# Three reordered queues in a convolution and mixture-of-experts kernel, and a normalisation moved to ScalarE

**Profiler page.** One profiled execution on the slowest core, in us unless ns is written; L12 is line 12 of the kernel. 1 busy time (PEld: TensorE's weight loads), 2 busy tenths in 40 slices (PEclk: granted clock), 3 DMA queues, 4 the chain that ended last, 5 costly groups with the idle time before them and its releaser, 6 DMA issues. The chain is left out here.

```text
span 6706.6 us, 176323 instructions
## 1 busy us (share of the span) xinstructions
PE 5360.5 (80%) x61952; PEld 3728.2 (56%) x61953; DVE 4285.3 (64%) x8406; ACT 3661.3 (55%) x5995; POOL 4413.7 (66%) x3124
## 2 busy tenths in 40 slices
PE   2777877777777787788855555579999999999984
PEld 2666666666666666667755555434444444444444
DVE  6888888888888888877777777623333333333331
ACT  2666666666666666667755665534444444444431
POOL 3777777777777777789833333356666666666641
PEclk9999999999999999999966666689999999999997
DMA  6232323232222232222232222199999999999978
GB/s 136 80 88 80 89 78 90 78 90 83 84 82 86 80 89 78 77 67 71 77 117 99 98 98 94 72 211 214 213 214 215 216 215 216 218 217 217 213 146 332
DMA packets 1130400, 891.41 MB, mean 133 GB/s; under 512 B 848946, under 2 KB 915634, under 8 KB 1130292
## 3 DMA queue, kind: packets, MB, share of 16 engines
q1 hardware_dynamic: 1006368, 574.90, 31.3%
q0 software_dynamic: 122304, 314.64, 21.3%
q10 hardware_dynamic: 1620, 0.64, 0.1%
HBM read 382.47 MB, written 440.40 MB: 123 GB/s over the span
## 5 line engine op out<-in xcount | busy, mean ns | idle before, releaser
L247 POOL TENSOR_TENSOR z<-z_leaky,z 128x1242 f16<-128x1242 f32 x512 | 1263.4, 2468 | 626.1 <-ACT z L306 626.1
L306 ACT ACTIVATE z<-z_leaky 128x1242 f16<-128x1242 f32 x512 | 634.6, 1239 | 1053.4 <-DVE z_leaky L404 1043.2
L1353 POOL DMA_INDIRECT tokens<-e_y,e_scatter_ids x512 | 803.4, 1569 | 501.2 <-ACT e_y L1399 384.1
L442 PE MATMUL z_ps<-c_up_cols_hi,v_hi 128*128 128x138 f16 (+1 forms) x5120 | 940.6, 229 | 0.0
L442 PE MATMUL z_ps<-c_up_cols_lo,v_hi 128*128 128x138 f16 (+1 forms) x5120 | 927.9, 223 | 0.0
L442 PE MATMUL z_ps<-c_up_cols_hi,v_lo 128*128 128x138 f16 (+1 forms) x5120 | 927.7, 224 | 0.0
L429 DVE SCALAR_TENSOR_TENSOR z_leaky<-z_ps,z_relu 128x828 f32<-128x828 f32 (+1 forms) x1024 | 770.6, 794 | 44.9 <-ACT z_relu L328 42.5
L1454 PE MATMUL e_h_ps<-e_xt_hi,e_w_hi 128*128 128x512 f16 x2048 | 776.9, 379 | 16.7 <-DMA e_xt_lo<-e_rows 16.7
L1454 PE MATMUL e_h_ps<-e_xt_lo,e_w_hi 128*128 128x512 f16 x2048 | 776.9, 379 | 0.0
L1454 PE MATMUL e_h_ps<-e_xt_hi,e_w_lo 128*128 128x512 f16 x2048 | 776.7, 379 | 0.0
L442 PE MATMUL w_ps<-c_down_main_hi,z 128*128 128x64 f16 x8192 | 447.3, 194 | 396.6 <-DVE w_lo L420 381.4
(11 more groups left out here) (227 smaller groups left out, 16021.4 us busy)
## 6 DMA issues: line engine op xcount, KB each, us to landing
e_w_f<-w_dram SPq DMA_DIRECT2D x192, 512.0 KB, 4.9
normed_rows<-zeros SPq DMA_DIRECT2D x132, 576.0 KB, 4.8
tokens<-zeros SPq DMA_DIRECT2D x132, 512.0 KB, 4.7
x_ring<-x_dram SPq DMA_DIRECT2D x128, 512.0 KB, 4.1
out_dram<-out_sb SPq DMA_DIRECT2D x512, 128.0 KB, 2.0
normed_rows<-r_rows SPq DMA_DIRECT2D x28, 1152.0 KB, 4.3
r_xs<-out_dram SPq DMA_DIRECT2D x31, 1024.0 KB, 5.2
tokens<-r_xt SPq DMA_DIRECT2D x28, 1024.0 KB, 6.5
```

What stands on the lines that cost most here:

```text
L247: pool.tensor_tensor(ZD[1][:, o].rearrange("p a b -> p (a b)"), zk[:, o], ZD[0][:, o].rearrange("p a b -> p (a b)"), ALU.subtract).then_in ...
L306: act.activation(ZD[0][:, o].rearrange("p a b -> p (a b)"), zk[:, o], ACT.Copy).then_inc(s_zh, 1)
L442: return pe.matmul(dst, a, b, start=first, stop=False, skip_group_check=True)
L1353: pool.indirect_dma_start(xtok, bass.IndirectOffsetOnAxis(ap=scatter_ids[:, s, t:t + 1], axis=0), yb[:, s, t], None, compute_op=ALU.add).t ...
```

**Old kernel.**

| stretch (us from the start) | PE | DVE | ACT | POOL | granted clock of TensorE |
|---|---|---|---|---|---|
| 500 to 3000 (convolution) | 1975.97 | 2075.97 | 1611.31 | 1948.09 | 0.99 |
| 3300 to 4150 (end of the convolution, then routing) | 499.84 | 630.06 | 492.88 | 335.03 | 0.70 |
| 4150 to 6600 (experts, last stage) | 2259.07 | 947.67 | 1059.89 | 1517.62 | 0.95 |
| whole span, 6706.6 | 5360.5 | 4285.3 | 3661.3 | 4413.7 | |

**Task.**

```python
# x: (8, 512, 64, 64) f32
x = x + conv(_ln_c(x))            # layer norm over channels, then:
#   conv: 2x upsampling by a separable 12-tap filter, + bias, leaky relu (0.2) * sqrt(2),
#         clip to +-256, separable 12-tap filter, 2x downsampling
t = _to_tokens(x)                 # 32768 tokens of 512
t = t + moe(_ln_t(t))             # layer norm over a token's 512 values
x = _from_tokens(t, x)

def _gate(x2, gate_w, gate_b):    # 64 experts in 8 groups
    scores = jax.nn.sigmoid(x2 @ gate_w.T)
    s = (scores + gate_b).reshape(T, G, E // G)
    group_scores = jax.lax.top_k(s, 2)[0].sum(-1)
    top_groups = jax.lax.top_k(group_scores, 4)[1]
    ...                           # other groups to -inf
    idx = jax.lax.top_k(s, 8)[1]
    w = jnp.take_along_axis(scores, idx, axis=1)
    w = w / w.sum(-1, keepdims=True) * 2.5
    return (w, idx)
# each expert takes its first 1024 tokens: (silu(x @ w1) * (x @ w3)) @ w2, times w, summed per token
```

**Modification.** On ScalarE, the convolution's steps in a lead are put in a new order: the copy of `w_ps` (lag 9) stands ahead of the conversion of the clipped tile (lag 7), and the two relus (lag 6) ahead of the tail columns (lag 8) and of the copy of `xn` (lag 2). In the routing the normalisation `xn = (xt - mean) * rstd` moves from GpSimd (`tensor_scalar`) to ScalarE (`Identity` with scale `rstd` and bias `-mean * rstd`, which VectorE computes as `nmr`), behind the scores, and `x_hi` of a block is done at the end of the iteration before. TensorE makes the counts ahead of the last of the four list tiles.

```diff
--- before.py
+++ after.py
@@ -298,34 +298,34 @@
                     wait(act, s_zmm, 2 * (g - 1))
                     act.activation(VD[0][:, o].rearrange("p i a -> p a i"), v_ps[:, :, 0:2 * VW],
                                    ACT.Copy).then_inc(s_vh, 1)
+                g, on = gated(k, 9)
+                if on:
+                    act.wait_ge(s_wmm, g + 1)
+                    wait(act, s_omm, g - 1)
+                    act.activation(WR[0][:, o], wr_ps[:, 0:(CG + 1) * H], ACT.Copy).then_inc(s_wh, 1)
                 g, on = gated(k, 7)
                 if on:
                     act.wait_ge(s_clip, g + 1)
                     wait(act, s_wmm, g - 1)
                     wait(act, s_zc, g - 1)
                     act.activation(ZD[0][:, o].rearrange("p a b -> p (a b)"), zk[:, o], ACT.Copy).then_inc(s_zh, 1)
-                g, on = gated(k, 9)
+                g, on = gated(k, 6)
                 if on:
-                    act.wait_ge(s_wmm, g + 1)
-                    wait(act, s_omm, g - 1)
-                    act.activation(WR[0][:, o], wr_ps[:, 0:(CG + 1) * H], ACT.Copy).then_inc(s_wh, 1)
+                    for n, (a, b) in enumerate(PARTS_Z):
+                        act.wait_ge(s_zmm, 2 * g + n + 1)
+                        wait(act, s_zk, 2 * (g - 1) + n + 1)
+                        act.activation(zr[:, a:b], z_ps[:, a:b, 0:3 * UP], ACT.Relu, scale=0.2).then_inc(s_zr, 1)
+                g, on = gated(k, 8)
+                if on:
+                    act.wait_ge(s_zl, g + 1)
+                    wait(act, s_wmm, g - 1)
+                    act.activation(ZT16[:, s], Z16[:, s, :, 0:CG, MAIN:UP], ACT.Copy).then_inc(s_zt, 1)
                 if s == 0:
                     g, on = gated(k, 2)
                     if on:
                         act.wait_ge(s_xn, g // 2 + 1)
                         wait(act, s_vmm, g - 2)
                         act.activation(XD[0][:, 1 - u // 2], xn[:, 1 - u // 2], ACT.Copy).then_inc(s_xh, 1)
-                g, on = gated(k, 8)
-                if on:
-                    act.wait_ge(s_zl, g + 1)
-                    wait(act, s_wmm, g - 1)
-                    act.activation(ZT16[:, s], Z16[:, s, :, 0:CG, MAIN:UP], ACT.Copy).then_inc(s_zt, 1)
-                g, on = gated(k, 6)
-                if on:
-                    for n, (a, b) in enumerate(PARTS_Z):
-                        act.wait_ge(s_zmm, 2 * g + n + 1)
-                        wait(act, s_zk, 2 * (g - 1) + n + 1)
-                        act.activation(zr[:, a:b], z_ps[:, a:b, 0:3 * UP], ACT.Relu, scale=0.2).then_inc(s_zr, 1)
 
             over_groups(act, lead, boundary)
 
...
...
@@ -805,6 +805,10 @@
                 d.need(j)
                 return d.did(dve.tensor_scalar(nrstd[:], rstd[:], -1.0, None, ALU.mult))
 
+            def offset(j):
+                d.need(j)
+                return d.did(dve.tensor_tensor(nmr[:], mv[:, :, 0], nrstd[:], ALU.mult))
+
             def logits(b, i):
                 if i == 0:
                     dve.wait_ge(s_g, b + 1)
@@ -818,7 +822,7 @@
                 j = stat(0, 0, i)
             AHEAD["ve"] = aggregate(0, j)
             AHEAD["rstd"] = scale_cols(0)
-            negated(AHEAD["rstd"])
+            offset(negated(AHEAD["rstd"]))
             for i in range(TB):
                 AHEAD["lg"] = logits(0, i)
             assert d.j == PRO, d.j
@@ -939,7 +943,7 @@
                 at["rstd"] = scale_cols(b + 1)
                 d.need(j)
                 j = d.did(dve.tensor_tensor(slot[:], slot[:], mk16[:], ALU.mult))
-                negated(at["rstd"])
+                sign = negated(at["rstd"])
                 d.need(j, settle=True)
                 for i in range(TB):
                     j = d.did(dve.max(t8[:, i], slot[:, i]))
@@ -947,6 +951,7 @@
                     d.need(k)
                     dve.tensor_scalar(flags[0:1, bass.ds(blk + 1, 1)], gmin[0:1, :], 0.0, None,
                                       ALU.is_lt).then_inc(s_flag, 1)
+                offset(sign)
                 logits(b + 1, 0)
                 d.need(j)
                 j = d.did(dve.tensor_scalar(at_i[:], t8[:], -1.0, None, ALU.add))
@@ -1008,21 +1013,8 @@
                 pool.wait_ge(s_xh, b + 1)
                 pool.tensor_tensor(lo_part(s), xn[:], hi_part(s), ALU.subtract).then_inc(s_xl, 1)
 
-            def normed(b, s):
-                pool.wait_ge(s_dd, step(b, "rstd"))
-                pool.sem_inc(s_pass, 1)
-                wait(pool, s_xl, b)
-                if not isinstance(b, int):
-                    pool.sem_inc(s_pass, 1)
-                for i in range(TB):
-                    m = pool.tensor_scalar(xn[:, i], xt[:, s, i], mv[:, i, 0:1], rstd[:, i:i + 1], ALU.subtract, ALU.mult)
-                m.then_inc(s_xn, 1)
-
-            normed(0, 0)
-
             def iteration(b, blk, q, s):
                 x_lo(b, s)
-                normed(b + 1, 1 - s)
 
             blocks(pool, iteration)
 
@@ -1031,6 +1023,7 @@
             def copied(b, s):
                 act.wait_ge(s_tr, b + 1)
                 wait(act, s_stx[s], (b - s) * 8)
+                wait(act, s_xn, b - 1)
                 act.activation(xt[:, s], t_ps[:], ACT.Copy).then_inc(s_xt, 1)
 
             def deviation(b):
@@ -1042,6 +1035,13 @@
                 for i in range(TB):
                     m = act.activation(sc[:, i], lg[:, i], ACT.Sigmoid, scale=nrstd[:, i:i + 1])
                 m.then_inc(s_sg, 1)
+
+            def normed(b, s):
+                wait(act, s_xl, b)
+                for i in range(TB):
+                    m = act.activation(xn[:, i], xt[:, s, i], ACT.Identity, scale=rstd[:, i:i + 1],
+                                       bias=nmr[:, i:i + 1])
+                m.then_inc(s_xn, 1)
 
             def x_hi(b, s):
                 act.wait_ge(s_xn, b + 1)
@@ -1060,6 +1060,8 @@
             copied(0, 0)
             deviation(0)
             scored(0)
+            normed(0, 0)
+            x_hi(0, 0)
             copied(1, 1)
 
             def iteration(b, blk, q, s):
@@ -1071,8 +1073,9 @@
                 if not first:
                     past_tile(b - 1, 1 - s, TB - 1)
                 copied(b + 2, s)
-                x_hi(b, s)
                 scored(b + 1)
+                normed(b + 1, 1 - s)
+                x_hi(b + 1, 1 - s)
 
             blocks(act, iteration)
 
@@ -1125,7 +1128,7 @@
             def iteration(b, blk, q, s):
                 turn(b + 2, s)
                 if not isinstance(b, int) or b:
-                    for i in range(TB):
+                    for i in range(TB - 1):
                         list_tile(pe, b - 1, blk, (q - 1) % QB, i)
                 pe.wait_ge(s_dd, step(b, "mk"))
                 for i in range(TB):
@@ -1135,6 +1138,8 @@
                 for j in range(TB):
                     m = pe.matmul(c_ps, tri16[:, 1], mk16[:, j], start=j == 0, stop=j == TB - 1, skip_group_check=True)
                 m.then_inc(s_p, 1)
+                if not isinstance(b, int) or b:
+                    list_tile(pe, b - 1, blk, (q - 1) % QB, TB - 1)
                 gate(b + 2, s)
 
             blocks(pe, iteration)
```

More of the change, by code:

```diff
@@ L677, in route_phase @@
         st6, mv = sb("st6", [P, TB, 6]), sb("mv", [P, TB, 2])
-        ve, sd, rstd, nrstd = (sb(n, [P, TB]) for n in ("ve", "sd", "rstd", "nrstd"))
+        ve, sd, rstd, nrstd, nmr = (sb(n, [P, TB]) for n in ("ve", "sd", "rstd", "nrstd", "nmr"))
         lg, sc, sg, sm = (sb(n, [P, TB, E]) for n in ("lg", "sc", "sg", "sm"))
@@ L744, in blocks @@
             over_blocks(eng, flags, NI, BPI // QB, one)
-        PRO, DSTEPS = 15, 69
+        PRO, DSTEPS = 16, 70
         def step(b, name):
```

**After the run.** The kernel now needs 10.0% less time.

The changed kernel takes 6038.97 us (median of 4 runs, 6036.22 to 6043.81) where the kernel before takes 6708.29 us beside it: a ratio of 0.9002, with a 95% interval of 0.8991 to 0.9013. It is 669 us faster.

A forecast was written before the change was run, and what follows sets the result against it. The prediction took a closed chain over three engines to bound the convolution, nearly half the time, with VectorE's own 5.3 us as the next bound. Sum: 6712 - 330 (convolution) - 150 (routing) = 6232 us; predicted 6230 us, range 6130 to 6370.

The forecast's parts named there:

- Main cause: Convolution: copying `w_ps` ahead of the conversion, while the clip runs, removes VectorE's 0.83 us wait before `w_lo`.
- the convolution's term: Convolution: about 0.65 of the 0.83 us wait won per group, some 330 us for 512 groups.
- a floor of 5.3 us: Convolution: once the wait for the `w_ps` copy goes, VectorE's own 5.3 us are the bound.
- the room that was not needed: Convolution: only 0.65 of 0.83 us counted as won, since TensorE (about 5.2 us) and GpSimd (near 5.4 us) follow closely.
- the ceiling: Convolution: VectorE's 0.83 us waits before `w_lo`, 420.5 us over the stage.
- pairs of steps near 5.4 us: Convolution, GpSimd: 78% busy, with pairs of steps near 5.4 us, named beside VectorE's 5.3 us bound.
- The allowance for TensorE: Convolution: loop from tail columns through products and relu back to tail columns, about 5.2 us, closely following VectorE's bound.
- The routing's sum: Routing: VectorE's 6.35 us wait per block for counts goes; roughly 5.3 us kept, some 150 us in 28 blocks.
- a cost on ScalarE: Routing: normalisation leaves GpSimd, not on the path, and adds about 2.3 us per block to ScalarE.
- The strongest way to a slower end: Convolution: late tail columns hold back next products, net 0.3 us, 150 us in 512 groups; 6860 us without routing gain; slower 0.03.

**Why the direction was right and the size too small.**

**Main cause, as forecast.** In the convolution VectorE's clip, ScalarE's conversion, ScalarE's copy of `w_ps`, VectorE's `w_lo`, statistics and leaky step, and the next clip made one closed chain. In it VectorE idled 0.84 us per lead (one step of the pipeline, in which each group of 8 channels moves on by one), waiting for a copy whose data was long there: in the kernel before, the last product into `w_ps` ended at 2202.08 us and the copy began at 2205.54.

```profile
2201.90 0.18 PE L442 MATMUL w_ps<-c_down_tail_corner_hi,zc 128*80 128x5 f16 x1
```

The new order takes the conversion (1.24 us) and the copy (0.65 us) out of the chain. With only that swap undone in the changed kernel the time went from 6039 to 6537 us, and the wait of 0.84 us was back; with the relus' and the tail columns' places undone instead it was 6042 us. So of the 669 us gained, some 498 us hang on one swap of two ScalarE instructions, and the rest of the new order there is worth nothing measurable.

**The step that failed: the size of the convolution's term.** The forecast took 6.1 us for the period (the time of a lead), 0.83 us of wait in it, a floor of 5.3 us that it called VectorE's own work, and kept 0.65 us per group, 330 us, so that TensorE and GpSimd had some room; that leaves a period of 5.45 us. Measured were 513 us, 1.0 us per group: in the seven images with statistics the period went from 6.38 to 5.28 us. Of the 0.45 us that the forecast lacks there, 0.28 are the period taken too short and 0.17 the room that was not needed, in 448 groups some 200 us. The last image took some 20 us of it back, since it gained 22 us where the forecast had 42. That 5.3 us is so near to the measured 5.28 is luck, as the second point shows.

- *The period was read from one interval.* It happened to be the shortest kind: two starts of `w_lo` in the stretch that was read are at 2200.03 and 2206.20 us. Others in the kernel before are 6.43, 6.17, 6.48, 6.30 and 6.42 us apart:

```profile
1729.92 0.76 DVE L420 TENSOR_TENSOR w_lo<-w_ps,w_hi 128x576 f16<-128x576 f32 x1 [0.82 <-ACT w_hi L311]
...
1736.35 0.76 DVE L420 TENSOR_TENSOR w_lo<-w_ps,w_hi 128x576 f16<-128x576 f32 x1 [0.82 <-ACT w_hi L311]
...
1742.52 0.76 DVE L420 TENSOR_TENSOR w_lo<-w_ps,w_hi 128x576 f16<-128x576 f32 x1 [0.82 <-ACT w_hi L311]
...
1749.00 0.76 DVE L420 TENSOR_TENSOR w_lo<-w_ps,w_hi 128x576 f16<-128x576 f32 x1 [0.94 <-ACT w_hi L311]
1750.26 0.72 DVE L363 BATCH_NORM_STATS2 parts<-x_ring  x2 [0.50 <-issue]
...
1755.30 0.76 DVE L420 TENSOR_TENSOR w_lo<-w_ps,w_hi 128x576 f16<-128x576 f32 x1 [0.82 <-ACT w_hi L311]
...
1761.72 0.76 DVE L420 TENSOR_TENSOR w_lo<-w_ps,w_hi 128x576 f16<-128x576 f32 x1 [0.82 <-ACT w_hi L311]
```

  The sum of waits named after `w_hi`, 420.5 us over the stage, was taken as the ceiling. All of VectorE's idle time was more: (1900 - 1581.5) / 296 = 1.08 us per lead from 500 to 2400 us, now (1900 - 1850.7) / 358 = 0.14 us. Even that was no ceiling, for VectorE's busy time fell too, from 5.34 to 5.18 us per lead. Part of the lost idle time is the 0.5 us called issue, once in four leads, ahead of the statistics: the idle time there was 43.1 us in that window before (37.5 of it called issue) and is 1.6 us after. It also went when, in the kernel before, only the statistics were moved ahead of `w_lo` (4.5 us), and stayed when only the swap was undone in the changed kernel (43.1 us). That it is register work which a blocked queue exposes fits all four kernels, but nothing isolated it.

- *The floor was put on the wrong engine.* VectorE's 5.3 us of work contained waiting that no view names. Its clip takes 0.74 to 0.81 us where no step of GpSimd runs as it starts, but 1.35 us in the mean before the change. From 500 to 2400 us of the kernel before, 289 of 296 clips start while a GpSimd instruction runs, and each of them ends 0.66 to 0.67 us behind the end of that instruction; in the kernel after it is so with 345 of 357. The clip of 1.29 us at 2203.07 in the kernel before ends at 2204.36, 0.66 us behind the end of this one:

```profile
2202.42 1.28 POOL L259 TENSOR_TENSOR x_less_mean<-x_ring,stats 128x512 f32 x1
```

  In the kernel after (VectorE's and GpSimd's timelines):

```profile
1607.24 1.90 DVE L404 TENSOR_SCALAR z_leaky<-z_leaky 128x1242 f32<-128x1242 f32 x1
...
1606.09 2.39 POOL L247 TENSOR_TENSOR z<-z_leaky,z 128x1242 f16<-128x1242 f32 x1
1608.56 0.91 POOL L250 TENSOR_TENSOR zc<-z,c_corner_mask_hi 128x160 f16<-128x160 f16 x1
```

  The clip begins at 1607.24 and ends at 1609.14, which is 0.66 us behind the end of GpSimd's subtraction at 1608.48; and `zc`, 0.47 us long in the kernel before, starts in that time and is recorded with 0.91 us. Each holds the other, and the held one counts as busy. The Trainium skill, "SBUF — State Buffer", section "SBUF: two separate sides", says that VectorE (in a two-port mode, or with two SBUF inputs against a GpSimd instruction that reads SBUF) and GpSimd take a shared port pair exclusively, for the whole instruction. By that rule, the trace agrees, in the 1.90 us against 0.81 and in the constant 0.66 us.

  What sets the changed convolution is GpSimd, as far as the runs show. It works 1834.2 us for 357.5 leads, 5.13 us each, in a period of 5.31 us, and by name it waits only 37.8 us, in 10 waits. The forecast had named it beside VectorE, with pairs of steps near 5.4 us. Three measurements speak against VectorE as the bound. With one more statistics instruction on VectorE in 448 leads, some 128 us of work at the least, the kernel grew by 20 us. With the relus late VectorE idled 157 us more ahead of its leaky step from 500 to 2400 us, and the kernel grew by 3 us. And in the last image, where VectorE has no statistics (0.67 us less per lead), the same wait of 0.84 us went, but the mean distance of two `w_lo` fell only from 5.50 us (308.1 us over 56) to 5.22 us (271.2 us over 52), with GpSimd 96% busy before and 98% after. GpSimd's 5.13 us are not all its own either: `zc` is 0.44 us longer than before the change, for the clip holds it. So the bound is GpSimd's steps together with the share of the clip that they must let pass. TensorE, 93% busy, is not excluded by a run of its own, but 85.3 us of its idle time were waits for GpSimd's `x_lo`. No kernel had GpSimd's work cut, so how far the period would fall then is open.

The allowance for TensorE (a loop of 5.2 us) was not needed: it waited for the tail columns 18.0 us in 358 leads.

**The routing's sum held (157 us, forecast 150), its parts less so.** TensorE's counts stood behind the last list tile, so behind ScalarE's late rows, and VectorE waited 6 to 7 us a block for them. In the kernel before (sum in us, times, longest):

```profile
DVE r_pos L927 <- PE r_p_ps L1136: 185.7, 27, 7.2
```

With the counts' place alone undone in the changed kernel the time was 6191 us, 152 us more, and the wait 188.6 us. With the counts' place alone changed in the old routing the routing took 807 us instead of 937, so 130 of the 157 us; moving the normalisation to ScalarE adds the last 27 us, and without the counts' move it adds 7. The forecast had all of the gain from the counts and took the normalisation for a cost on ScalarE that leaves 150 us; instead it gained. That the sum came out within 7 us is in part luck. It took 2.92 us a block on ScalarE, not the 2.3 that the forecast scaled from a wider copy. This cost nothing: ScalarE worked 22.7 us in a block of 27.8 us, not 24 in 26 as the forecast had it, and VectorE, busy 711 us of the stage's 936 before, is busy 711 of 779 us now. VectorE's instructions that GpSimd held changed with the order: `r_over` fell from 3.05 to 0.42 us, 74 us in all, and the one-hot rows rose from 380 to 454 ns over 864, taking 77 us back (269.1 to 346.2 us of busy time). The granted clock of TensorE in this stage rose from 0.69 to 0.78, and was 0.70 with the counts put back; what part of the gain it carries, no run separates.

**The strongest way to a slower end** that the forecast named, tail columns that come too late for TensorE, didn't happen. TensorE waited 18.0 us for them and ScalarE's copy 76.6 us for the products behind them, but with the tail columns ahead of the relus again, where that second wait was 12.3 us, the kernel was no faster (6042 us).

**What to carry to other kernels.**

In a pipeline where no engine is full, find the closed chain and then look for an instruction in it whose data was ready long before its turn; putting it ahead of the instruction that waits can take both out of the chain, and nothing else in the same reordering may matter. What that is worth ends where the next bound begins: here 1.89 us left the chain and 1.10 us per turn were won. Read a period from the mean over many turns, never from one, and count all idle time of the chain's engine, not only the one named wait. Before calling an engine's busy time a floor, compare the shortest and the mean duration of its instructions: what lies between can be waiting for another engine. This holds for every engine that looks full, here for GpSimd as well as for VectorE.

**What the runs showed of the hardware.**

- A VectorE `tensor_scalar` of 128x1242 f32 within SBUF took between 0.74 and 2.01 us. Where it started beside a running GpSimd instruction, it ended 0.66 us behind that one's end, whether it had started 0.1 or 1.2 us before it. Its mean followed these meetings: 1347 ns before, 1374 ns after, 905 ns with the relus late, 1227 ns with more statistics, 840 ns with the statistics ahead of `w_lo` in the kernel before. GpSimd's `zc` took 469 ns in the mean before and 907 ns after, where the clip stands between it and the subtraction.
- In the routing a 128x256 `tensor_tensor` on VectorE took 0.42 us alone and up to 3.60 us beside GpSimd's 4.1 us subtraction, and a 128x512 one 3.85 us in the mean where the counts alone were moved in the routing, against 0.69 us in the kernel before.
- ScalarE's `Identity` with a scale and a bias per partition took 0.80 us for 128x512 f32 within SBUF.
